# Joining a GNN kernel's neighbour-sum stage to the stage before it, with earlier score weights and packed tile numbers

## The chip, the cores and the metric

The program runs on one core of one Trainium2 chip. A core has TensorE (PE; its weight loads are listed apart as PEld), VectorE (DVE), ScalarE (ACT), GpSimd (POOL) and SyncE (SP), each with an instruction queue of its own, and 16 DMA engines. The metric is the device time of one execution in microseconds; less is better.

## The reference, cut to what matters

A graph of 625 nodes has 20,625 directed edges (10,000 drawn ones, each in both directions, and a self-loop per node), sorted by `dst`. Four stages run on its 625x128 node table, each followed by a residual and a layer norm:

```python
x = layernorm(x + sage_pool_2_layers(x, src, dst))
x = layernorm(x + segment_sum(x[src], dst))     # "propagation"
x = layernorm(x + gat_3_layers(x, src, dst))    # 4, 4 and 1 heads
x = layernorm(x + moe_3_layers(x, src, dst))
# sage layer: h = relu(x @ Wp.T + bp); agg = segment_max(h[src], dst)
#             out = x @ Ws.T + agg @ Wn.T + b
# gat layer:  xp = x @ W; s = sum(xp * a_src); d = sum(xp * a_dst) per head
#             softmax over a node's edges of leaky_relu(s[src] + d[dst])
```

## The kernel before, in words

The nodes are T = 5 tiles of P = 125. Every stage is a function that opens a block, in which each engine has a program of its own, and all engines meet at the end of a block before any goes on. The order within an engine is the order of its code; semaphores tie the engines.

`adjacency` counts the edges into the dense matrix `count_t` (dst tile, 5 x 625), which later stages use. The edges lie in 165 chunks of 125, five chunks (RING) to a group, 33 groups. Since they are sorted by `dst`, a group meets one tile of destination nodes, or two, so that VISITS = 37 (group, tile) visits cover all (STEPS = 185 chunk visits). For each chunk DVE writes `onehot` (125x625, source node of each edge; `one_hot`, L553), and per visit `dst_hot` (destination node; by DVE at L557 for even visits, by ACT at L406 and L410 for odd ones). PE multiplies the two into the PSUM rows of the visit's tile (`count_visit`: a matmul of 500 columns at L471 and one of 126 at L473). The tile is only known at run time: DVE works it out per visit, `tile_of`, and copies it to the int32 row `tile_reg`; PE reads that number into a register at the start of each visit (`value_load`, L467) and forms the PSUM addresses from it. The loop of both engines turns once per two visits (odd one, then even one). `onehot` has five slots; slot k is written for visit v+1 only once PE has used it for visit v (`onehot_used`). Meanwhile ACT's queue has started two broadcast DMAs of about 5 MB each (`src_all`, `keep_all`, L390 and L391), and SP's queue the store of the first pooled rows (L334). L496, L414 and L587 to L589 end the stage.

`sage` runs the two SAGE layers. Per layer, 33 groups of 625 edges go through one-hot matmuls (L844) or row gathers (L1031), a running maximum on DVE (L1106), transposes back (L854) and stores to DRAM (L1001, L1004); at the end POOL gathers one row per node (L1041), PE transposes it (L881), ACT copies it (L971) and PE adds the neighbour product (L779 in layer 0, L781 in layer 1). Between the layers DVE has `floor_counts` (L1144 to L1152) and then layer 1's first one-hots (L1097); it next waits for the new pooled rows (`split_parts`, L1113). After layer 1 DVE has `scale_counts` (L1159), the sum at L1172, the score weights (L1178 and L1181: six products of a GAT weight matrix with an attention vector, `att_prod`, and six sums over columns into the last columns of `w_gat`), and then per tile the residual sum and the norm's statistics (L1184, L1186, L1188), one square root on ACT (L981), a reciprocal (L159) and five normalised tiles `xa` (L162).

`propagate` is a block of its own. SP starts seven DMAs of MoE weights and biases. PE forms for each source tile s the sum over destination tiles d of `count_t[d, s].T @ xa[d]` in bank s (L1213, the loop over s outside: each bank is finished before the next is begun). DVE follows with L1226, L1228 and L1230 per tile, ACT with L1220, DVE with L159 and L162 into `xb`.

`gat` begins with five transposes of `xb` (L1344), two ACT copies (L1440, L1442) into `x_t`, and the first layer's features `x @ w_gat` (L1356); DVE and ACT take scores and features (L1519, L1520, L1447), PE spreads the first head's row (L1369), runs 12 matmuls whose result nobody reads (`keep_warm`, L1376), and the attention steps start. `moe` follows and takes the second half of the time.

## Time and profile before

| what | value |
|---|---|
| median of 3 runs | 833.59 us (833.28 to 840.45) |
| the profiled execution | 830.26 us |
| its span, first to last instruction | 828.3 us |
| busy in the span: PE, DVE, ACT, POOL | 726.3 us (88%), 588.9 us (71%), 446.8 us (54%), 170.1 us (21%) |
| mean granted TensorE clock, of 2.4 GHz | 0.95 |

The span leaves out 1.96 us of the execution that lie around it. A busy share is an average over stages with different limits, so it doesn't tell what an edit in one stage is worth; the timeline of that stage does. In the timeline rows the first number is the start, the second how long the piece took, `xN` how many instructions were merged, and the bracket the idle time of that engine just before, with what ended it. An fp32 matmul appears as two instructions.

### The profile page before, as it was taken

The page shows a single profiled execution, that of the slowest core. Times are in us where ns is not written, and L with a number is a line of the kernel's source. Part 1 is how long each engine was busy: PE and PEld are TensorE (multiplying, and loading weights), DVE is VectorE, ACT ScalarE, POOL GpSimd, SP SyncE. Part 2 cuts the span into 40 slices and gives each one's busy share as a digit, 9 for nine tenths or more (in the row PEclk, how much of TensorE's full clock was granted, in tenths as well). Part 3 has the DMA queues.
Part 4 walks back from the last instruction along what each step waited for, and adds up shares of the span by engine and source line. Part 5 has one row for each costly group of instructions (what it writes and reads, how often), then busy time and mean ns, then how long its engine had stood idle before and what let it go on. Part 6 is the DMA issues. An engine that isn't in the chain of part 4 may idle for free. (4 is left out here: it accounts for less than half of the span.)

```text
span 828.3 us, 14523 instructions
## 1 busy us (share of the span) xinstructions
PE 726.3 (88%) x4697; PEld 635.4 (77%) x4698; DVE 588.9 (71%) x1185; ACT 446.8 (54%) x710; POOL 170.1 (21%) x154
## 2 busy tenths in 40 slices
PE   5778699999889999668989986999999999999995
PEld 4455499898689898457868865788977899778985
DVE  6799888887578887747968975675557654666444
ACT  0566477765357765318858863365352635435451
POOL 8000077771358881400000000000000000000000
PEclk9999989999699999568999998999999999999999
DMA  7943135564235564250000000301113012010100
GB/s 123 222 149 133 41 75 141 144 147 117 64 78 144 147 152 119 63 202 26 2 1 1 1 1 1 101 2 52 51 52 101 0 51 101 3 47 0 51 0 15
DMA packets 69523, 60.56 MB, mean 73 GB/s; under 512 B 11157, under 2 KB 63526, under 8 KB 69102
## 3 DMA queue, kind: packets, MB, share of 16 engines
q1 hardware_dynamic: 58604, 41.43, 17.7%
q10 hardware_dynamic: 1404, 10.91, 4.6%
q0 software_dynamic: 9472, 7.67, 4.4%
q8 instruction: 24, 0.39, 0.2%
q14 instruction: 19, 0.16, 0.1%
HBM read 37.70 MB, written 22.16 MB: 72 GB/s over the span
## 5 line engine op out<-in xcount | busy, mean ns | idle before, releaser
L844 PE MATMUL psum<-src_hot,parts 125*128 125x312 f32 (+1 forms) x920 | 145.6, 313 | 14.8 <-DVE running L1106 12.7
L844 PEld LDWEIGHTS psum<-src_hot,parts 125*128 125x128 f32 x920 | 135.1, 191 | 19.0 <-DVE running L1106 10.3
L1106 DVE TENSOR_TENSOR_SCAN running<-keep_all,running,psum 128x625 f32<-128x625 f32 (+1 forms) x64 | 96.8, 1512 | 27.2 <-PE psum L854 16.4
L1031 POOL DMA_INDIRECT res<-pooled_rows,src_index x50 | 67.2, 1344 | 112.2 <-issue 97.1
L2027 DVE TENSOR_TENSOR hidden_lo<-hidden_row,hidden_hi 128x640 fp32r<-128x640 f32 x48 | 39.6, 824 | 67.5 <-ACT hidden_row L1946 67.5
L1097 DVE TENSOR_SCALAR src_hot<-src_all,node_col 125x626 fp32r (+1 forms) x163 | 82.7, 567 | 5.8 <-PE psum L844 5.4
L1946 ACT ACTIVATE hidden_hi<-psum,b_strong 128x640 fp32r<-128x640 f32 x48 | 38.1, 794 | 86.7 <-PE psum L1734 86.7
L956 ACT COPY rows<-psum 125x640 f32<-125x640 f32 x66 | 45.0, 681 | 63.9 <-PE psum L854 56.6
L1734 PE MATMUL psum<-w_hi,hidden_hi 128*128 128x256 f32 x240 | 70.6, 294 | 7.5 <-DVE hidden_lo L2027 7.5
L471 PE MATMUL psum<-onehot,dst_hot 125*125 125x500 bf16 x185 | 57.5, 396 | 14.9 <-DVE onehot L553 14.0
L1031 POOL DMA_INDIRECT got<-pooled_rows,src_index x50 | 66.2, 1325 | 17.8 <-issue 14.0
L1734 PE MATMUL psum<-w_lo,hidden_hi 128*128 128x256 f32 x240 | 67.8, 283 | 0.0
L1734 PE MATMUL psum<-w_hi,hidden_lo 128*128 128x256 f32 x240 | 67.7, 282 | 0.0
L553 DVE TENSOR_SCALAR onehot<-node,visit_ends 125x625 bf16<-125x625 f16 x185 | 58.0, 382 | 7.7 <-PE psum L473 7.4
L1734 PE MATMUL psum<-agg_hi,w_hi 128*128 128x320 f32 x192 | 62.1, 323 | 0.2
L1734 PE MATMUL psum<-agg_lo,w_hi 128*128 128x320 f32 x192 | 59.3, 309 | 0.0
L1734 PE MATMUL psum<-agg_hi,w_lo 128*128 128x320 f32 x192 | 59.3, 309 | 0.0
L933 ACT ACTIVATE agg_t<-src_all,minus_col 125x625 f16 (+1 forms) x67 | 52.2, 815 | 8.1 <-PE psum L844 6.2
L1402 PE MATMUL psum<-feats,prob_t 125*125 125x65 f32 (+1 forms) x450 | 55.3, 270 | 1.4 <-DVE prob_t L1544 1.3
L1734 PEld LDWEIGHTS psum<-w_hi,hidden_hi 128*128 128x128 f32 x240 | 45.8, 191 | 12.0 <-issue 10.8
L1402 PEld LDWEIGHTS psum<-feats,prob_t 125*125 125x125 f32 x450 | 52.7, 188 | 2.3 <-DVE prob_t L1544 2.1
L938 ACT ACTIVATE src_hot<-agg_t,ones 125x625 fp32r<-125x625 f16 x67 | 52.3, 813 | 1.4
(289 smaller groups left out, 1575.8 us busy)
## 6 DMA issues: line engine op xcount, KB each, us to landing
max_rows<-rows SPq DMA_DIRECT2D x66, 280.0 KB
w_raw<-in_L_gnn_strong_W SPq DMA_DIRECT2D x24, 512.0 KB, 4.2
keep_all<-keep_row ACTq DMA_DIRECT2D x1, 5156.2 KB
src_all<-src_row ACTq DMA_DIRECT2D x1, 5035.4 KB
w_raw<-in_L_gnn_weak_W SPq DMA_DIRECT2D x6, 512.0 KB, 4.1
max_rows<-rows SPq DMA_DIRECT2D x66, 32.5 KB
b_weak<-in_L_gnn_weak_b SPq DMA_DIRECT2D x1, 1500.0 KB
res<-pooled_rows,src_index POOLq DMA_INDIRECT x50
```

Source lines behind the costliest of these rows:

```text
L471: nc.tensor.matmul(psum[0:P, ds(tile * 512, WIDE)], lhs, onehot[:, k, 0, 0:WIDE], start=False, stop=False, skip_group_check=True)
L553: return nc.vector.tensor_scalar(onehot[:, k, side, 0:N], node[:, :], column, None, ALU.is_equal)
L844: last = nc.tensor.matmul(messages(n, hi)[:, lo:hi], parts[:, part, s, :], src_hot[:, h % 2, s, lo:hi], start=k == 0, stop=k == 2 * T - 1)
L933: last = nc.scalar.activation(distance[:, t - (T - 2), :], g.src_all[:, ds(group * N, N)], ACT.Abs, bias=g.minus_col[:, t - (T - 2):t - (T ...
L938: last = nc.scalar.activation(src_hot[:, h % 2, t, 0:N], distance[:, t - (T - 2), :], ACT.Relu, bias=g.ones[0:P, 0:1], scale=-1.0)
L956: nc.scalar.copy(rows[:, n % 2, :, :].rearrange("p j f -> p (j f)"), turned_rows(n)).then_inc(rows_copied, 1)
L1031: pool.indirect_dma_start(out=got[q % 2][:, j, :], out_offset=None, in_=g.pooled_rows[layer], in_offset=bass.IndirectOffsetOnAxis(ap=g.src ...
L1097: last = nc.vector.tensor_scalar(src_hot[:, h % 2, t, :], g.src_all[:, ds(group * N, N + 1)], g.node_col[:, t:t + 1], None, ALU.is_equal)
L1106: nc.vector.tensor_tensor_scan(running[:, n % 2, :], g.keep_all[:, ds(group * N, N)], taken(n), 0.0 if first else running[:, (n + 1) % 2, ...
L1402: last = nc.tensor.matmul(sum_at(layer, s), prob_t[:, k % 2, j * P:(j + 1) * P], feats_of(layer)[:, j, h, :], start=j == 0, stop=j == T - 1)
L1734: last = nc.tensor.matmul(to, lefts[i], rights[j], start=start and n == 0, stop=stop and n == 2)
L2027: nc.vector.tensor_tensor(hidden_lo[:, m, :], hidden_row[:, n % 2, :], hidden_hi[:, m, :].bitcast(F32), ALU.subtract).then_inc(hidden_lo_r ...
```

## The change

Three edits.

1. Edge counting: DVE packs the tile numbers of visits 1 to 36 four to an integer, 3 bits each, by three short instructions in place of one copy (`packed`, `tile_reg`). PE's loop turns once per four visits: one `value_load` at its head, then a shift and a mask in registers for each visit. Visit 0 uses tile 0 with no load.
2. The score weights move from behind layer 1 to between the layers, behind `floor_counts` and ahead of layer 1's first one-hots.
3. `propagate` is gone as a block. Its PE, ACT and DVE work stands at the end of `sage`; d (a source tile of the products) is now the outer loop, so that the products of tile d are issued as soon as `xa[d]` is normalised and all five banks stay open to the last d. Eight unread matmuls stand ahead of the products and four behind them, into bank 7. The five transposes of `xb` and their copies to `x_t` also stand in `sage`, tile by tile, in banks 5, 6, 7, 0, 1, with one copy each. SP's seven DMAs now start with `gat`.

```diff
@@ adjacency @@
+        tile_reg = sb("tile_reg", [1, VISITS // PACKED], I32)
+        packed = sb("packed", [1, 2, VISITS // PACKED])
...
-                def count_visit(v, parity, pair):
+                def count_visit(v, tile, parity, pair):
                     pe.wait_ge(dst_hot_ready_s if parity else dst_hot_ready_v, pair + 1)
-                    tile = pe.value_load(tile_reg[0:1, ds(v, 1)], min_val=0, max_val=T - 1)
                     for k in range(RING):
                         pe.wait_ge(onehot_ready, v * RING + (k + 1))
...
-                    count_visit(0, 0, 0)
-                    with pe.Fori(0, VISITS // 2) as i:
-                        count_visit(i * 2 + 1, 1, i)
-                        count_visit(i * 2 + 2, 0, i + 1)
+                    count_visit(0, 0, 0, 0)
+                    with pe.Fori(0, VISITS // PACKED) as i:
+                        tiles = pe.value_load(tile_reg[0:1, ds(i, 1)], min_val=0, max_val=8 ** PACKED - 1)
+                        for n in range(1, PACKED + 1):
+                            count_visit(i * PACKED + n, (tiles >> (3 * (n - 1))) & 7, n % 2, i * (PACKED // 2) + n // 2)
...
-                nc.vector.tensor_copy(tile_reg[:, :], tile_of[0:1, :].rearrange("p (v k) -> p v k", k=RING)[:, :, 0]).then_inc(tiles_ready, 1)
+                digits = tile_of[0:1, RING:].rearrange("p (i n k) -> p n i k", n=PACKED, k=RING)
+                nc.vector.scalar_tensor_tensor(packed[:, 0, :], digits[:, 3, :, 0], 8.0, digits[:, 2, :, 0], ALU.mult, ALU.add)
...
@@ sage, tensor, behind both layers @@
+                for _ in range(8):
+                    nc.tensor.matmul(g.bank(7)[0:P, 0:WIDE], g.ident_bf[0:P, 0:P], some, start=True, stop=True)
+                for d in range(T):
+                    pe.wait_ge(g.normalised, 1 + d + 1)
+                    for s in range(T):
+                        last = nc.tensor.matmul(g.bank(s)[0:P, 0:D], g.count_t[:, d, s * P:(s + 1) * P], g.xa[:, d, :],
+                                                start=d == 0, stop=d == T - 1)
+                        if d == T - 1:
+                            last.then_inc(summed, 1)
+                for _ in range(4):
+                    nc.tensor.matmul(g.bank(7)[0:P, 0:WIDE], g.ident_bf[0:P, 0:P], some, start=True, stop=True)
+                for t in range(T):
+                    pe.wait_ge(g.normalised, (T + 1) + 1 + t + 1)
+                    nc.tensor.transpose(g.bank((5 + t) % 8)[:, 0:P], g.xb[:, t, :], g.ident[0:P, 0:P]).then_inc(g.xb_turned, 1)
@@ sage, scalar @@
+                for k in range(2):
+                    act.wait_ge(g.mean_ready, T * (k + 1))
...
+                for t in range(T):
+                    act.wait_ge(g.xb_turned, t + 1)
+                    nc.scalar.copy(g.x_t[:, 0, t * P:(t + 1) * P], g.bank((5 + t) % 8)[:, 0:P]).then_inc(g.xb_t_ready, 1)
@@ sage, vector @@
                     if layer == 0:
                         floor_counts()
+                        score_weights()
...
-                dve.wait_ge(g.gat_loaded, 16 * 12)
-                for i, (kt, h, c) in enumerate(GAT_SHAPES):
...
                 g.normalise(g.res, g.xa, 0)
...
+                for t in range(T):
+                    dve.wait_ge(summed, 2 * T + t + 1)
...
+                dve.wait_ge(g.std_ready, 2)
+                g.normalise(g.res, g.xb, 1)
@@ propagate: the whole function goes; gat @@
+            @block.sync
+            def _(sp):
+                g.load_weak(sp, 0)
+                g.load_strong(sp, 0, 0)
+                g.load_strong(sp, 0, 1)
...
-                for t in range(T):
-                    ins = nc.tensor.transpose(g.wide(SUM)[:, t * P:(t + 1) * P], g.xb[:, t, :], g.ident[0:P, 0:P])
...
-                act.wait_ge(x_turned, 1)
-                nc.scalar.copy(g.x_t[:, 0, 0:WIDE], g.wide(SUM)[:, 0:WIDE]).then_inc(x_t_ready, 4)
```

On PE, in the counting loop, an even visit of the program before stands so (an ISA row is a register step or a wait; REGISTER_ALU is arithmetic in registers):

```order
L466 REGISTER_ALU
L467 ISA [waits dst_hot_ready_v]
L467 TENSOR_LOAD tile_reg
L467 ISA x2
L469 ISA
L471 ISA [waits onehot_ready]
L471 MATMUL psum<-onehot,dst_hot 125x500
L473 ISA
L473 MATMUL psum<-onehot,dst_hot 125x126
```

and the same place, second visit of the four, in the changed one:

```order
L470 REGISTER_ALU
L472 ISA [waits dst_hot_ready_v]
L474 REGISTER_ALU [waits onehot_ready]
L474 REGISTER_ALU
L474 ISA
L474 MATMUL psum<-onehot,dst_hot 125x500
L476 ISA
L476 MATMUL psum<-onehot,dst_hot 125x126
```

The load TENSOR_LOAD with its two ISA rows has left the visit, and two register steps have come; one load stands at the head of the four visits, ahead of these rows.

On DVE, behind layer 1, ahead of the residual sums, the program before has (`x_t` is the space of `att_prod`; the last three of the six pairs of score weights are shown):

```order
L1178 TENSOR_TENSOR x_t<-w_gat,att 128x512 [waits dve_chain]
L1181 TENSOR_REDUCE w_gat<-x_t 128x2x4 [waits dve_chain]
L1178 TENSOR_TENSOR x_t<-w_gat,att 128x2x128 [waits dve_chain]
L1181 TENSOR_REDUCE w_gat<-x_t 128x2 [waits dve_chain]
L1178 TENSOR_TENSOR x_t<-w_gat,att 128x2x128 [waits dve_chain]
L1181 TENSOR_REDUCE w_gat<-x_t 128x2 [waits dve_chain]
L1184 TENSOR_TENSOR res<-psum,xa 125x128 [waits sage_summed,dve_chain]
L1186 BN_STATS ln_stats<-res 125x6 [waits added]
L1188 BN_AGGR ln_mv<-ln_stats 125x2 [waits stats_ready]
```

and the changed one:

```order
L1201 TENSOR_TENSOR count<-count,psum 125x625 [waits count_ready,degree_spread]
L1201 TENSOR_TENSOR count<-count,psum 125x625 x4
L1215 TENSOR_TENSOR log_count<-log_count,far 125x3125 [waits log_ready]
L1219 TENSOR_TENSOR res<-psum,xa 125x128 [waits sage_summed,dve_chain]
L1221 BN_STATS ln_stats<-res 125x6 [waits added]
L1223 BN_AGGR ln_mv<-ln_stats 125x2 [waits stats_ready]
L1219 TENSOR_TENSOR res<-psum,xa 125x128 [waits sage_summed]
L1221 BN_STATS ln_stats<-res 125x6 [waits added]
```

The residual sums now come straight behind L1215, the old L1172; all twelve score-weight instructions stand before layer 1 instead.

On PE, from the last neighbour product of `sage` to the first features, before:

```order
L781 MATMUL psum<-w_sage,agg_t 125x128 [waits agg_ready]
L895 UNCONDITIONAL_BRANCH
L1209 UNCONDITIONAL_BRANCH [waits barrier_Pool_Activation_PE_DVE_SP_release]
L1213 MATMUL psum<-xa,count_t 125x128 x25
L1201 UNCONDITIONAL_BRANCH
L1340 UNCONDITIONAL_BRANCH [waits barrier_Pool_Activation_PE_DVE_SP_release]
L1344 MATMUL psum<-ident,xb 128x125 [waits gat_loaded]
L1344 MATMUL psum<-ident,xb 128x125 x4
L1356 MATMUL psum<-w_gat,x_t 125x264 [waits gat_x_t_ready] x5
```

and changed, from the third d on (ahead of it stand L909, the eight unread matmuls, and the products of the first two d):

```order
L913 MATMUL psum<-xa,count_t 125x128 [waits normalised]
L913 MATMUL psum<-xa,count_t 125x128 x4
L913 MATMUL psum<-xa,count_t 125x128 [waits normalised]
L913 MATMUL psum<-xa,count_t 125x128 x4
L913 MATMUL psum<-xa,count_t 125x128 [waits normalised]
L913 MATMUL psum<-xa,count_t 125x128 x4
L918 MATMUL psum<-ident_bf 125x500 x4
L921 MATMUL psum<-ident,xb 128x125 [waits normalised] x5
L757 UNCONDITIONAL_BRANCH
L1350 UNCONDITIONAL_BRANCH [waits barrier_Pool_Activation_PE_DVE_SP_release]
L1361 MATMUL psum<-w_gat,x_t 125x264 [waits xb_t_ready,gat_loaded]
L1361 MATMUL psum<-w_gat,x_t 125x264 [waits xb_t_ready] x4
```

One of the two meeting points (barrier) is gone, each tile's five products have a wait of their own, and the transposes stand ahead of the meeting point.

## Rows read from the trace of the kernel before

**Rows 1.** The waits, 30 to 98 us: who waited for whom, us in total, times, longest.
```profile
DVE onehot L553 <- PE psum L473: 3.1, 17, 0.3
```

**Rows 2.** The timeline of the counting loop: first even visit, one turn, last even visit.
```profile
29.21 1.55 DVE L553 TENSOR_SCALAR onehot<-node,visit_ends 125x625 bf16<-125x625 f16 x5
...
60.65 1.55 DVE L553 TENSOR_SCALAR onehot<-node,visit_ends 125x625 bf16<-125x625 f16 x5
61.74 0.42 PE L471 MATMUL psum<-onehot,dst_hot 125*125 125x500 bf16 x1 [0.28 <-DVE onehot L553]
62.37 1.57 DVE L553 TENSOR_SCALAR onehot<-node,visit_ends 125x625 bf16<-125x625 f16 x5 [0.16 <-PE psum L473]
63.85 0.81 DVE L557 TENSOR_TENSOR dst_hot<-node,visit_dst 125x625 bf16<-125x625 f16 x1
63.86 0.42 PE L471 MATMUL psum<-onehot,dst_hot 125*125 125x500 bf16 x1 [0.55 <-DVE onehot L553]
...
96.03 1.56 DVE L553 TENSOR_SCALAR onehot<-node,visit_ends 125x625 bf16<-125x625 f16 x5
98.49 0.22 PE L473 MATMUL psum<-onehot,dst_hot 125*125 125x126 bf16 x1
```

**Rows 3.** One source line, L473: the register steps (min, median, max ns).
```profile
L473 PEldq FUSED_REGOPS  x37: 55/60/65, 25.2 to 97.2; - x37
```

**Rows 4.** SP's waits, 60 to 110 us, at the end of `adjacency`.
```profile
SPq L310 <- DMA pooled_rows<-adj_pool_n: 70.5, 1, 70.5
SPq L310 <- PEq L310: 7.4, 1, 7.4
```

**Rows 5.** The timeline between the SAGE layers.
```profile
221.91 1.19 POOL L1041 DMA_INDIRECT xb<-max_rows,run_end  x1 [0.30 <-issue]
225.95 0.41 PE L881 MATMUL psum<-ident,xb 125*128 125x125 f32 x1
228.13 0.45 DVE L1113 TENSOR_SCALAR parts<-xb 125x128 fp32r<-125x128 f32 x2 [9.08 <-ACT xb L951]
```

**Rows 6.** The timeline behind layer 1, to the products of `propagate`.
```profile
339.02 3.41 DVE L1172 TENSOR_TENSOR log_count<-log_count,far 125x3125 f32<-125x3125 f32 x1
339.74 3.74 POOL L1041 DMA_INDIRECT xb<-max_rows,run_end  x1 [0.30 <-issue]
345.29 1.19 POOL L1041 DMA_INDIRECT xb<-max_rows,run_end  x1 [0.30 <-issue]
348.98 1.35 PE L781 MATMUL psum<-w_sage,agg_t 128*125 128x128 f32 x4
349.03 0.29 DVE L1184 TENSOR_TENSOR res<-psum,xa 125x128 f32<-125x128 f32 x1
351.94 0.26 DVE L1184 TENSOR_TENSOR res<-psum,xa 125x128 f32<-125x128 f32 x1
353.35 1.37 DVE L162 TENSOR_SCALAR xa<-res,ln_mv,ln_rstd 125x128 f32<-125x128 f32 x5
355.26 8.24 PE L1213 MATMUL psum<-xa,count_t 125*125 125x128 f32 x50 [4.93 <-PEq L748]
```

**Rows 7.** The same timeline further on: two last residual sums, `xb`, first features.
```profile
362.45 0.29 DVE L1226 TENSOR_TENSOR res<-psum,xa 125x128 f32<-125x128 f32 x1 [0.26 <-PE psum L1213]
363.54 0.29 DVE L1226 TENSOR_TENSOR res<-psum,xa 125x128 f32<-125x128 f32 x1 [0.26 <-PE psum L1213]
364.97 1.37 DVE L162 TENSOR_SCALAR xb<-res,ln_mv,ln_rstd 125x128 f32<-125x128 f32 x5
368.25 4.76 PE L1356 MATMUL psum<-w_gat,x_t 128*125 128x264 f32 x10 [0.52 <-ACT x_t L1440]
```

**Rows 8.** Windows: length, busy of PE, PEld, DVE, ACT, POOL, clock, DMA share, GB/s.
```profile
359.00:360.00 1.00, 1.00 (x7) 1.00 (x6) 0.10 (x1) 0.00 (x0) 0.00 (x0) 0.50 1.08 387
361.00:362.00 1.00, 1.00 (x11) 1.00 (x11) 0.59 (x2) 0.00 (x0) 0.00 (x0) 1.00 1.06 371
```

**Rows 9.** The timeline of `gat`: its 12 unread matmuls.
```profile
376.40 4.20 PE L1376 MATMUL psum<-ident_bf 125*125 125x500 bf16 x12 [1.88 <-ACT feats L1447]
```

More of the change, by code:

```diff
@@ L203, in build @@
             g.w_raw = ex("w_raw", [FULL, 3, EXPERT])
-            propagate(nc, g)
             gat(nc, g)
@@ L1152, in floor_counts, with score_weights @@
                     chain.link(nc.vector.reciprocal(g.recip_deg[:, :], g.recip_deg[:, :]))
+                def score_weights():
+                    dve.wait_ge(g.gat_loaded, 16 * 12)
+                    for i, (kt, h, c) in enumerate(GAT_SHAPES):
+                        for side in range(2):
+                            to = att_prod[:, 0:kt, 0:h * c]
+                            chain.link(nc.vector.tensor_tensor(to, g.w_gat[i][:, :, 0:h * c],
+                                                               g.att[i][:, side, :].unsqueeze(1).broadcast_to([FULL, kt, h * c]), ALU.mult))
+                            at = h * c + side * h
+                            chain.link(nc.vector.tensor_reduce(g.w_gat[i][:, :, at:at + h], to.rearrange("p k (h c) -> p k h c", h=h), AX.X, ALU.add))
                 def scale_counts():
@@ L1190, in _ @@
                 g.normalise(g.res, g.xa, 0)
-                g.dve_links = chain.done
-def propagate(nc, g):
-    with ExitStack() as ctx:
-        def sem(name):
-            return ctx.enter_context(nc.semaphore(name))
-        summed = sem("prop_summed")
-        with nc.Block() as block:
-            @block.sync
-            def _(sp):
-                g.load_weak(sp, 0)
-                g.load_strong(sp, 0, 0)
-                g.load_strong(sp, 0, 1)
-                sp.dma_start(g.b_weak[:, :, :], g.a["L3_gnn_weak_b"].rearrange("l e f -> l (e f)").partition_broadcast(P)).then_inc(g.b_weak_loaded, 16)
-            @block.tensor
-            def _(pe):
-                for s in range(T):
-                    for d in range(T):
-                        last = nc.tensor.matmul(g.bank(s)[0:P, 0:D], g.count_t[:, d, s * P:(s + 1) * P], g.xa[:, d, :],
-                                                start=d == 0, stop=d == T - 1)
-                    last.then_inc(summed, 1)
-            @block.scalar
-            def _(act):
-                act.wait_ge(g.mean_ready, T + T)
-                nc.scalar.activation(g.ln_std[:, :], g.ln_mv[:, :, 1], ACT.Sqrt, bias=g.eps[0:P, 0:1]).then_inc(g.std_ready, 1)
-            @block.vector
-            def _(dve):
                 for t in range(T):
-                    dve.wait_ge(summed, t + 1)
+                    dve.wait_ge(summed, 2 * T + t + 1)
                     nc.vector.tensor_tensor(g.res[:, t, :], g.bank(t)[0:P, 0:D], g.xa[:, t, :], ALU.add).then_inc(g.added, 1)
@@ L1232, in _ @@
                 g.normalise(g.res, g.xb, 1)
+                g.dve_links = chain.done
 def gat(nc, g):
```

33 lines of the change are left out of this document (17 added, 16 removed).

## The prediction

> **What bounds the kernel now.** I read the waits first, then the timeline of each stretch that the change touches, then the windows for the clock. The last stage, half of the time, isn't touched, so only four stretches count, and each has a limit of its own.
>
> In the counting loop VectorE (DVE) sets the pace. A turn is two visits; from the first even visit to the last the loop takes 96.03 - 29.21 = 66.8 us for 17 turns, 3.93 us each [rows 2]. In a turn DVE makes five one-hots (60.65 to 62.37, 1.72 us), five more (62.37 to 63.85, 1.48 us) and a `dst_hot` (0.72 us). The two groups of five are the same work, and the first is 0.24 us longer since the next one-hot waits for PE [rows 2]; that wait occurs 17 times [rows 1]. PE is late there because it begins the even visit at 61.74, though its first one-hot, begun at 60.65, has long been there: what holds PE is the load of the tile number. So PE isn't the bound, but its late start costs DVE a wait per turn, and at the end PE finishes (98.49 + 0.22 = 98.71) 1.12 us behind DVE (96.03 + 1.56 = 97.59).
>
> Between the layers DVE is idle for 9.08 us until the new rows come [rows 5]. Behind layer 1 DVE is the bound for a while: the sum at L1172 ends at 339.02 + 3.41 = 342.43, the residual sums begin at 349.03, and between them lie only the score weights, 6.6 us. PE's last neighbour product is done at 348.98 + 1.35 = 350.33, while the last residual sum starts at 351.94 [rows 6].
>
> In `propagate` PE is the bound. The products start 0.54 us after `xa` is done (354.72 to 355.26) [rows 6]; the last sum starts at 363.54 and the features at 368.25 [rows 7]. For the first five microseconds the granted clock is 0.50, the lower level of 1.2 GHz, and from 361 it is 1.00, 2.4 GHz [rows 8]. At the higher level five products take 363.54 - 362.45 = 1.09 us, 0.218 each [rows 7], so 0.436 at the lower.
>
> **The change part by part.**
>
> *Packed tile numbers.* A load goes from three visits in four; two register steps come, of 0.06 us each [rows 3]. PE gained at most 0.28 us a visit by losing the whole gap at 61.74, and the even visits need 0.24 to free DVE. The four-visit head still has its load, but it stands ahead of an odd visit, where the gap is already 0.55 us today and DVE waits for nothing, since a `dst_hot` gives PE 0.72 us there [rows 2]. DVE's turn becomes 1.48 + 1.48 + 0.72 = 3.68 us, and 17 x 0.24 = 4.1 us go. PE then follows DVE closely, and behind the last one-hot only one chunk is left, about 0.45 us (a matmul of 0.42 and the step to it) in place of 1.12: 0.7 us. Together 4.8 us. Bounds: nothing if PE stays late, 5.8 if the five also run closer than today. The added small DVE instructions, some 0.3 us, lie before the first visit, where PE comes later than DVE anyway: cost nothing. What is late next is the DMA behind the loop: SP sees the pooled rows stored 7.4 us before all engines meet [rows 4], so it covers the 4.8 with 2.6 to spare.
>
> The Trainium skill, "DMA: Bandwidth & Descriptors", in its table of latency facts gives a floor of about 600 ns for a `tensor_load`. The trace has gaps of 0.28 and 0.55 us ahead of visits that hold one [rows 2], so it agrees in size at best. By the page 27 loads less would be an estimate of 16 us of PE time; the sum stays with DVE's 4.1, for PE doesn't pace the loop.
>
> *Score weights.* Moved, 6.6 us of DVE come into 9.08 us of idle time [rows 5]: cost nothing, 2.5 us of cover left. If the cover were gone, it would be up to 6.6. Behind layer 1 the residual sums follow PE: they need (351.94 - 349.03) / 4 = 0.73 us each [rows 6], the fourth product is done near 349.8, and the last sum starts at 350.5, 1.4 us earlier. So `xa` begins at 351.9 and its first tile is there at 352.2.
>
> The Trainium skill, "SBUF — State Buffer", section "Who interferes with whom", says that a DVE instruction with two SBUF inputs contends with a GpSimd instruction that reads SBUF. The trace agrees where DVE has a long one: the gather issued at 339.74 beside L1172 took 3.74 us [rows 6], against 1.19 for others [rows 5]. Where it has short ones it doesn't show: the gather at 345.29, beside the score weights, took 1.19 [rows 6].
>
> *The join.* PE's queue now has eight unread matmuls of 500 columns behind the last neighbour product. At 1.2 GHz that is 500 / 1200 = 0.42 us each, 3.3 us: 350.3 to 353.6; twelve of the kind took 4.20 us, part of them at each level [rows 9]. They delay the products behind `xa`'s first tile (352.2) by 1.4 us, but the products still start 1.6 us earlier than now. In the trace PE began at 355.26 and the clock was up between 360 and 361, some 5 us on [rows 6, 8]. Counted from 350.3 it comes at about 355.0, so that (355.0 - 353.6) / 0.436 = 3 products run at the lower level and 22 at the higher, and PE ends at 353.6 + 1.4 + 22 x 0.218 = 359.8. Now all banks finish together: the first is ready 4 x 0.218 before the end, at 358.9, and DVE's five sums, hidden till now, are exposed: the last starts at 358.9 + 4 x 0.73 = 361.8, against 363.54. Gain 1.7 us; this is why so much faster products give so little. Behind it, `xb` is done at 366.34 today and the features start 1.91 us later [rows 7]: meeting point 0.5, five transposes, a copy of four tiles. With tiles turned as they come, one transpose and one copy, some 0.65 us, and the meeting point of 0.54 are left: 0.7 us less. The join with the score weights gives 2.4 us. Bounds: a loss of 1.5 (clock low throughout, below) and a gain of 4.8 (the clock stays up into the features). SP's seven DMAs start 10 us later, with over 100 us to their first use; hidden.
>
> Sum: 4.8 + 1.7 + 0.7 = 7.2 us. The profiled execution goes from 830.26 to 823.1. That execution was 3.3 us under the median of 833.59, so the median goes to 826.4.
>
> **The rivals.**
>
> *The clock is up for the features.* They take 4.76 us at the lower level [rows 7]; at the higher, half: 2.4 us more, 824.0. For it: PE now has products, four unread matmuls and transposes right ahead. Against: DVE's sums and the norm leave it idle for some 3 us between them.
>
> *The clock comes late.* The 25 products take 25 x 0.436 = 10.9 us, to 364.5; the first bank is ready at 362.8 and the last sum starts at 365.7, 2.2 us later than today in place of 1.7 earlier: 830.3. For it: before `propagate` the clock was 0.50 although PE worked in between. Against: in `gat` twelve such matmuls and the work behind them brought it up.
>
> *DVE's wait stays,* since the register steps and the multiplications behind them hold PE as the load did: 4.1 us don't come, 830.5. Against it are 0.12 us of steps for a load of 0.28 or more.
>
> *The gathers between the layers are held up.* The last is issued at 221.91 + 1.19 = 223.1; the one in layer 1 needed 2.2 us from its end to its transpose, so this one is there at 225.3 and used at 225.95 [rows 5]: 0.6 us of slack. If four gathers each wait for a product of 0.43 to 0.7 us, 1.9 us are lost: 828.3. The page on SBUF speaks for this one, the gather at 345.29 against it.
>
> *PE becomes the bound of the counting loop,* the case on the other side. A visit takes PE 63.86 - 61.74 - 0.55 = 1.57 us apart from its gap [rows 2]. It decides when the gaps of four visits bring PE over DVE's present 2 x 3.93 = 7.86 us by more than the 2.4 / 9 us that the join gives back, that is at 0.46 us a visit. If each visit kept the full 0.55 and paid four register steps of 0.06 besides, four visits would be 4 x 2.36 = 9.4 us, 9 x 1.6 = 14 us more in all, less 2.4: 845. Against it: the longer gap goes with the load and the loop's head, and both are left once in four.
>
> *The loop's gain is eaten by the DMA.* If the pooled rows landed over 2.6 us later than now, the engines would wait for them, at the limit the whole 4.8: 831.2.
>
> **How the numbers follow.** A difference of 1% (8.3 us) is about what a measurement of this kernel can tell from none. Chances: forecast 0.52 (826.4; its own range 824 to 828.5, from half a microsecond to a whole one on each of the three terms and the point where the clock rises), clock up for the features 0.18, clock late 0.10, DVE's wait stays 0.08, gathers 0.06, PE the bound 0.04, DMA 0.02. Faster by over 1% means below 825.3: the features' rival and a good third of the forecast, 0.38. Slower by over 1% is the case on the other side with a little of two others going wrong together, 0.05. The rest, 0.57, is within 1%. The range takes in the late clock and the staying wait on one side, the clock in the features with a full 5.8 in the loop on the other: 822 to 831.
>
> **What would show it.** Right: an even visit's one-hots followed by the odd ones without idle time, a turn of 3.7 us, and PE ending half a microsecond behind DVE; DVE still idle, some 2.5 us, ahead of L1113's successor; unread matmuls of 0.42 us and a clock of 1.00 two or three products after them; five residual sums in a row at 0.73 us. Wrong: DVE idle in front of odd one-hots, gathers between the layers of over 1.7 us, a clock of 0.50 in most products, or a total gain under 3 or over 11 us.

## The result, and the profile after

| what | before | changed |
|---|---|---|
| median of 20 runs each | 838.27 us (828.86 to 844.32) | 832.51 us (822.90 to 836.86) |
| the profiled execution, its span | 830.26, 828.3 us | 827.53, 825.7 us |
| ratio of the times | | 0.994, 95% interval 0.991 to 0.997 |

An execution over 1.5% above the fastest of its kernel counts as slow, and the ratios here and below leave slow ones out and compare on one chip, so they are not quotients of the medians shown. By the ratio the changed kernel is 0.6% faster, by 5 us; the medians lie 5.8 us apart. The forecast was 7.2 us, 0.9%. The median that was given for it, 826.4, and its range of 822 to 831 miss the measured 832.51. The kernel before moved as well: 833.59 us in its first three runs, 838.27 in twenty.

Now the stretches one by one. First the counting loop, which was to turn once in 3.68 us without a wait on VectorE (DVE). The timeline of the changed kernel, with TensorE's (PE's) rows at the two loop heads (the other PE rows and ACT's are left out here and below where a fence shows single rows):

```profile
54.35 0.81 DVE L566 TENSOR_TENSOR dst_hot<-node,visit_dst 125x625 bf16<-125x625 f16 x1
54.59 0.42 PE L474 MATMUL psum<-onehot,dst_hot 125*125 125x500 bf16 x1 [0.87 <-DVE onehot L562]
55.21 3.22 DVE L562 TENSOR_SCALAR onehot<-node,visit_ends 125x625 bf16<-125x625 f16 x10
58.34 0.81 DVE L566 TENSOR_TENSOR dst_hot<-node,visit_dst 125x625 bf16<-125x625 f16 x1
59.06 3.02 DVE L562 TENSOR_SCALAR onehot<-node,visit_ends 125x625 bf16<-125x625 f16 x10
61.99 0.80 DVE L566 TENSOR_TENSOR dst_hot<-node,visit_dst 125x625 bf16<-125x625 f16 x1
62.24 0.42 PE L474 MATMUL psum<-onehot,dst_hot 125*125 125x500 bf16 x1 [0.86 <-DVE onehot L562]
62.86 0.39 DVE L562 TENSOR_SCALAR onehot<-node,visit_ends 125x625 bf16<-125x625 f16 x1
```

The reader should compare starts, not idle times. From `dst_hot` to `dst_hot` one turn takes 3.99 us (54.35 to 58.34), the next 3.65 (58.34 to 61.99), and so on in turn: 3.82 on the mean, against 3.93 [rows 2]. The short turn is the forecast one. The long one follows PE's loop head (the branch and the load), which stands ahead of the odd visits at 54.59 and 62.24. It loses 0.14 us behind `dst_hot` (54.35 to 55.21 is 0.86, against 0.72 at 58.34) and 0.20 within the ten one-hots (3.22 against 3.02). Such short waits hardly appear in the table of waits. Here is DVE's line of it for 30 to 94 us, where [rows 1] had 17 waits of DVE (us in total, times, longest):

```profile
DVE onehot L562 <- PE psum L476: 0.6, 2, 0.3
```

What the head consists of is seen on PE's queue (L490 is the loop's branch, L491 the load; min, median, max ns; 40 to 90 us):

```profile
L491 PEldq TENSOR_LOAD <-tile_reg x6: 298/299/309, 45.9 to 84.0; - x6
L491 PEldq FUSED_REGOPS  x6: 151/151/151, 46.2 to 84.4; - x6
L490 PEldq COMPARE_BRANCH  x6: 207/208/212, 45.5 to 83.6; - x6
```

Between the layers DVE's idle time is down from 9.08 us [rows 5] to 1.15, so the score weights fitted. The gathers beside them took 1.2 us each (one of five is shown):

```profile
219.30 1.19 POOL L1072 DMA_INDIRECT xb<-max_rows,run_end  x1 [0.30 <-issue]
219.59 0.43 DVE L1191 TENSOR_TENSOR x_t<-w_gat,att 128x256 f32<-128x256 f32 x1
227.54 0.23 DVE L1144 TENSOR_SCALAR parts<-xb 125x128 fp32r<-125x128 f32 x1 [1.15 <-ACT xb L976]
```

Behind layer 1 (compare [rows 6, 7]):

```profile
349.34 1.35 PE L790 MATMUL psum<-w_sage,agg_t 128*125 128x128 f32 x4
350.48 3.54 PE L909 MATMUL psum<-ident_bf 125*125 125x500 bf16 x8
350.76 0.26 DVE L1219 TENSOR_TENSOR res<-psum,xa 125x128 f32<-125x128 f32 x1
352.16 1.37 DVE L164 TENSOR_SCALAR xa<-res,ln_mv,ln_rstd 125x128 f32<-125x128 f32 x5
353.82 5.95 PE L913 MATMUL psum<-xa,count_t 125*125 125x128 f32 x50
359.00 0.29 DVE L1228 TENSOR_TENSOR res<-psum,xa 125x128 f32<-125x128 f32 x1 [5.47 <-PE psum L913]
361.91 0.26 DVE L1228 TENSOR_TENSOR res<-psum,xa 125x128 f32<-125x128 f32 x1
```

and its windows (columns as in [rows 8], the clock third from the end):

```profile
354.00:355.00 1.00, 1.00 (x9) 1.00 (x8) 0.00 (x0) 0.00 (x0) 0.00 (x0) 0.76 0.00 0
366.00:367.00 1.00, 1.00 (x3) 0.78 (x4) 0.00 (x0) 0.00 (x0) 1.00 (x1) 0.50 0.11 17
```

The last residual sum of layer 1 starts at 350.76 (forecast 350.5), `xa` at 352.16 (351.9), the products end at 359.77 (359.8), and the five residual sums stand in a row, 0.73 us apart, the last at 361.91 (361.8). The features start at 365.97 and run at 1.2 GHz, as before. This part came out as worked.

The last thing to see is at the start, where nothing was changed. Before, ScalarE (ACT) began its pooled activations at 21.84 us; in the changed kernel:

```profile
20.98 1.55 DVE L562 TENSOR_SCALAR onehot<-node,visit_ends 125x625 bf16<-125x625 f16 x5
25.02 0.70 ACT L398 ACTIVATE parts<-psum 125x640 fp32r<-125x640 f32 x1 [10.78 <-DMA keep_row<-zero]
26.37 1.09 PE L434 MATMUL psum<-zero 1*125 1x500 bf16 x2 [8.46 <-ACT adj_pool_n L399]
28.53 0.91 DVE L562 TENSOR_SCALAR onehot<-node,visit_ends 125x625 bf16<-125x625 f16 x2 [5.99 <-PE psum L476]
```

DVE's first one-hots are there at 21, and then it waits 6 us: for PE, which clears the banks only once ACT has read them, and ACT's queue waits for the small edge rows to land in DRAM. ACT began its activations 3.2 us later than in the trace of before, and the first counting matmul came 2.4 us later (27.61 against 25.17). The kernels below start with the same code and have it anywhere from 23.6 to 28.7, so I take it for chance. In this pair of traces it took more than the loop gave: PE's last counting matmul ends at 99.44, against 98.71 before.

### The profile page after: what moved, and what is told of

It is laid out like the page before. It is cut to its first block and busy times, and to the rows that moved or that the text cites. A ratio compares the mean times of both kernels' runs of the same rounds, so it can differ in the third digit from the quotient of the medians.

```text
span 825.7 us, 14465 instructions
## 1 busy us (share of the span) xinstructions
PE 728.0 (88%) x4709; PEld 636.4 (77%) x4710; DVE 589.0 (71%) x1187; ACT 448.1 (54%) x713; POOL 168.8 (20%) x154
## 5 line engine op out<-in xcount | busy, mean ns | idle before, releaser
L853 PE MATMUL psum<-src_hot,parts 125*128 125x312 f32 (+1 forms) x920 | 145.7, 314 | 14.6 <-DVE running L1137 12.8
L853 PEld LDWEIGHTS psum<-src_hot,parts 125*128 125x128 f32 x920 | 135.1, 191 | 18.8 <-DVE running L1137 10.4
```

Source lines behind the costliest of these rows:

```text
L853: last = nc.tensor.matmul(messages(n, hi)[:, lo:hi], parts[:, part, s, :], src_hot[:, h % 2, s, lo:hi], start=k == 0, stop=k == 2 * T - 1)
```

## The experiments

All traces are read at the same places: the first counting matmul; a turn of the loop, as the mean of the sixteen between PE's starts of visit 4 and visit 36; the stretch from the start of the last neighbour product (L790 or L781) to the first features; and the last stage, `moe`, from its first transpose to the first output matmul, whose code is the same everywhere.

| kernel | first count | turn | to features | `moe` | median (runs) | ratio to before (95%) |
|---|---|---|---|---|---|---|
| before | 25.2 | 3.93 | 18.33 | 306.3 | 838.27 (20) | |
| changed | 27.6 | 3.82 | 15.70 | 306.1 | 832.51 (20) | 0.994 (0.991 to 0.997) |
| changed, again | 27.3 | 3.82 | 15.66 | 306.1 | 828.53 (6) | 0.989 (0.983 to 0.994) |
| packing alone | 26.5 | 3.83 | 17.85 | 313.1 | 829.59 (6) | 0.990 (0.985 to 0.994) |
| weights alone | 27.3 | 3.92 | 16.79 | 306.2 | 836.45 (12) | 0.996 (0.993 to 1.000) |
| all but packing | 28.7 | 3.93 | 15.77 | 313.9 | 837.73 (12) | 0.995 (0.990 to 0.999) |
| two numbers each | 26.9 | 3.82 | 14.90 | 306.1 | 825.7 (1) | |
| six numbers each | 23.6 | 3.78 | 14.87 | 306.1 | 823.2 (1) | |
| heads before even visits | 26.9 | 3.74 | 15.08 | 306.2 | 831.5 (10) | 0.992 (0.988 to 0.997) |
| without the eight | 26.2 | 3.82 | 16.70 | 315.7 | 834.58 (1) | |
| early activations | 21.5 | 3.81 | 15.75 | 306.2 | 824.38 (6) | 0.989 (0.983 to 0.995) |
| both | 21.7 | 3.75 | 15.28 | 306.2 | 828.35 (6) | 0.985 (0.978 to 0.992) |
| both, SyncE spreads | 21.7 | 3.75 | 15.98 | 317.4 | 827.75 (6) | 0.985 (0.979 to 0.990) |

The kernel before, run again beside these sets, had medians of 837.26 to 839.14. The turns agree within 0.02 us wherever the loop is the same, while the medians of six runs scatter by more than the parts are worth: packing alone has a lower one than the changed kernel's twenty, and all but packing has 837.73, no lower than the 837.26 of the kernel before beside it. So the parts are judged by the traces, one of each kernel.

### Packing alone

The kernel before with the packed tile numbers and nothing else.

```diff
-                    tile = pe.value_load(tile_reg[0:1, ds(v, 1)], min_val=0, max_val=T - 1)
...
+                        tiles = pe.value_load(tile_reg[0:1, ds(i, 1)], min_val=0, max_val=8 ** PACKED - 1)
```

> The kernel before with the packed tile numbers alone. Theory A (the load at the loop's head costs more than the loads that went: in the changed kernel's trace the turns alternate between 3.65 and 4.00 us): mean turn 3.8 us, the loop from its first matmul to its last 71.5 to 72 us against 73.5 before, gain of the whole 1.5 to 3 us, ratio about 0.997. Theory B (the prediction; that trace was unlucky): turn 3.68 us, gain 4.8 us, ratio 0.994. Theory C (packing is worth nothing, all of the gain is the join's): loop 73.5 us, ratio 1.000.

The turn is 3.83, as in the whole change. From the first to the last counting matmul it takes 71.7 us, as in the other three traces with the same loop and start (71.6 to 71.7), against 73.3, 73.7 and 73.7 in the three with the old one: 1.9 us less on the mean. The loop was to give 4.8. Theory A has it.

### Weights alone

```diff
                     if layer == 0:
                         floor_counts()
+                        score_weights()
```

> The kernel before with the score weights alone moved between the layers. Theory A (idle time covers them): VectorE is still idle over 1 us ahead of the new rows, the residual sums follow TensorE, xa comes 1.2 to 1.6 us earlier: ratio 0.998. Rival (the gathers between the layers are held up by the two-input products, or the one-hots come late): layer 1 begins up to 1.9 us later, ratio 1.000 to 1.001.

To the features it takes 16.79 us, against 18.33 and 17.85 in the two kernels with the weights behind layer 1: 1.3 us less than their mean. The idle time covered the weights, but barely: DVE waited only 0.30 us for the new rows, where over 1 us was expected. With the weights between the layers it is 0.21 to 1.47 us in ten traces and 4.59 in one (all but packing); with them behind layer 1 it is 9.08 and 7.25.

### All but packing

The changed kernel with the counting loop of before.

> The changed kernel with the kernel before's counting loop: score weights and join, no packing. Theory A: the stretch from the last gathered tile's transpose to the first features is 2.6 us shorter than before (16.9 against 19.5), ratio 0.996 to 0.997, and with the packing run it adds up to the whole change. Rival (the join's gain depends on where the clock rises): the stretch differs by 2 us or more between this run and the changed kernel's.

15.77 us to the features, 1.0 less than with the weights alone. Weights and join together give 2.3 to 2.4 us where 2.4 were forecast.

### Two and six tile numbers to an integer

```diff
-    PACKED = 4
+    PACKED = 2
```

The code that packs is written for any number, with one short DVE instruction less than there are numbers.

> The changed kernel with two tile numbers to an integer, so that the loop of TensorE (PE) turns once per two visits and its head (branch and load) stands ahead of every odd visit: 18 heads and 18 loads, against 9 of the changed kernel and 18 heads with 36 loads before. Chain theory: what a head costs is a fixed time from the last one-hot before it to PE's first matmul behind it (1.62 us in both traces), and DVE waits only where this chain comes later than its own work; worked through with the durations of the trace (one-hot 0.293 apart, dst_hot 0.72, one-hot ready to free again 0.62) it gives 3.81 us a turn here, as good as the changed kernel's measured 3.82, since in the changed kernel a head costs 0.33 and a turn without one nothing. Rival, each load has a price: 36, 18 and 9 loads would give 3.93, 3.86 and 3.82. Second rival, each head costs the same 0.34 over 3.65: 3.99, slower than before.

> The changed kernel with six tile numbers to an integer: 6 heads and 6 loads. Chain theory: two turns in three have no head and take 3.65 us, one takes 3.95 to 3.99: mean 3.76, and the loop is about 1 us shorter than that of the changed kernel (3.82). Rival, each load has a price of 0.11/27 of a turn: 3.81, no difference to see.

Measured 3.82 and 3.78, where the chain theory has 3.81 and 3.76. With twice the loads and heads the loop is no slower; a price per load (3.86) or per head (3.99) would have shown. At six numbers the mean alone decides less, since a price per load gives 3.81 there; the turns one by one do. The rows with six numbers (PE's rows only at the head):

```profile
54.20 0.81 DVE L568 TENSOR_TENSOR dst_hot<-node,visit_dst 125x625 bf16<-125x625 f16 x1
57.85 0.80 DVE L568 TENSOR_TENSOR dst_hot<-node,visit_dst 125x625 bf16<-125x625 f16 x1
61.50 0.80 DVE L568 TENSOR_TENSOR dst_hot<-node,visit_dst 125x625 bf16<-125x625 f16 x1
61.71 0.42 PE L474 MATMUL psum<-onehot,dst_hot 125*125 125x500 bf16 x1 [0.87 <-DVE onehot L564]
62.33 3.27 DVE L564 TENSOR_SCALAR onehot<-node,visit_ends 125x625 bf16<-125x625 f16 x10
65.52 0.81 DVE L568 TENSOR_TENSOR dst_hot<-node,visit_dst 125x625 bf16<-125x625 f16 x1
```

Two turns of 3.65 us and one of 4.02. With a head in every turn, at two numbers, they are all alike:

```profile
57.32 0.81 DVE L568 TENSOR_TENSOR dst_hot<-node,visit_dst 125x625 bf16<-125x625 f16 x1
57.38 0.42 PE L474 MATMUL psum<-onehot,dst_hot 125*125 125x500 bf16 x1 [0.86 <-DVE onehot L564]
58.04 3.19 DVE L564 TENSOR_SCALAR onehot<-node,visit_ends 125x625 bf16<-125x625 f16 x10
61.14 0.81 DVE L568 TENSOR_TENSOR dst_hot<-node,visit_dst 125x625 bf16<-125x625 f16 x1
```

PE now comes only 0.06 us after `dst_hot` begins, as DVE was already held back in the turn ahead.

### The heads ahead of even visits

```diff
+                    def several(i, visits):
+                        tiles = pe.value_load(tile_reg[0:1, ds(i, 1)], min_val=0, max_val=8 ** PACKED - 1)
+                        for n in range(visits):
+                            count_visit(i * PACKED + (2 + n), (tiles >> (3 * n)) & 7 if n else tiles & 7, n % 2, i * (PACKED // 2) + (1 + n // 2))
+
                     count_visit(0, 0, 0, 0)
-                    with pe.Fori(0, VISITS // PACKED) as i:
...
+                    count_visit(1, pe.value_load(tile_reg[0:1, VISITS // PACKED:VISITS // PACKED + 1], min_val=0, max_val=T - 1), 1, 0)
+                    with pe.Fori(0, (VISITS - 2) // PACKED) as i:
+                        several(i, PACKED)
+                    several((VISITS - 2) // PACKED, (VISITS - 2) % PACKED)
```

Visits 34 to 36 follow the loop with a load of their own; the packing on DVE (not shown) is changed to match.

> The changed kernel with the heads moved: the groups of four visits begin at visit 2 in place of 1, so that each head (branch and load) stands ahead of an even visit, behind DVE's dst_hot, and visit 1 and the last three stand outside the loop. Same number of visits, one load more. Chain theory: from the last one-hot of the odd visit PE needs the same fixed 1.62 us, but DVE has 0.72 us of dst_hot to do there, so the next one-hots wait 0.15 us in place of 0.33: a turn with a head 3.79, mean 3.72 against 3.82, 1.8 us less over 18 turns. Rival, that the head's 0.33 us is paid wherever it stands: 3.82. The original prediction's picture (heads cost nothing ahead of odd visits, 0.24 ahead of even ones) would make it slower than 3.82.

```profile
56.35 0.80 DVE L576 TENSOR_TENSOR dst_hot<-node,visit_dst 125x625 bf16<-125x625 f16 x1
59.99 0.80 DVE L576 TENSOR_TENSOR dst_hot<-node,visit_dst 125x625 bf16<-125x625 f16 x1
61.65 0.42 PE L474 MATMUL psum<-onehot,dst_hot 125*125 125x500 bf16 x1 [0.85 <-DVE onehot L572]
63.84 0.80 DVE L576 TENSOR_TENSOR dst_hot<-node,visit_dst 125x625 bf16<-125x625 f16 x1
```

The turn is 3.74: a head now costs 0.2 us (3.64 and 3.85) in place of 0.34. From the first to the last counting matmul it takes 69.6 us, 2.1 less than in the four traces above. Of these, 1.3 us are the loop's from visit 4 on; the other 0.8 lie ahead of visit 4, where this trace has fewer long matmuls (6 against 10 or 11; they are described under "Both"), and I don't count it as the heads'. The picture of the prediction, in which a head is free ahead of odd visits and not ahead of even ones, is the wrong way round: it costs more ahead of odd ones.

### Without the eight unread matmuls

```diff
-                for _ in range(8):
-                    nc.tensor.matmul(g.bank(7)[0:P, 0:WIDE], g.ident_bf[0:P, 0:P], some, start=True, stop=True)
```

> The changed kernel without the eight unread matmuls ahead of the propagation products (the output is unchanged). In the changed kernel PE works without a pause from 350.5 and the clock rises at about 354.5; the products take 353.8 to 359.8. Theory A, the clock rises some 4 us after PE's work resumes: PE is now idle until the first normalised tile at 352.2, the clock rises at about 356.6, ten products run at 1.2 GHz and fifteen at 2.4: 4.3 + 3.3 = 7.6 us, end 360.0, so the stretch from the last neighbour product to the features stays within 0.5 us of 15.7. Theory B, the clock rises at the same point without them: five products slow, twenty fast, end 358.9, the stretch 0.9 us shorter. Theory C, it doesn't rise during the products: 25 x 0.436 = 10.9 us, end 363.3, the stretch 3.5 us longer.

```profile
351.18 8.20 PE L911 MATMUL psum<-xa,count_t 125*125 125x128 f32 x50 [1.87 <-DVE xa L164]
```

```profile
355.00:356.00 1.00, 1.00 (x6) 1.00 (x6) 0.00 (x0) 0.00 (x0) 0.00 (x0) 0.50 0.00 0
356.00:357.00 1.00, 1.00 (x10) 1.00 (x9) 0.00 (x0) 0.00 (x0) 0.00 (x0) 0.85 0.00 0
```

The granted clock is 0.50 up to 356 and rises to 2.4 GHz between 356 and 357, 5 us after the products began, so the products took 8.20 us in place of 5.95, and the stretch 16.70 in place of 15.70. Theory A had the mechanism and half a microsecond too little. The eight take PE 3.3 us and hold the products up by 1.3, and they give 1.0 us net in this pair. It is one trace without them: in the nine traces with the join and the eight the stretch is 14.87 to 15.98, so that the gain may lie anywhere from 0.7 to 1.8 us. At the short end, 14.9 with two and six numbers, the clock was up from the first product on.

### ACT's two pooled activations ahead of its wait

```diff
-                act.wait_ge(g.rows_written, 48)
-                act.dma_start(g.src_all[:, 0:E], g.src_row.partition_broadcast(P)).then_inc(g.edges_spread, 16)
...
                 act.wait_ge(pooled, 1)
...
                 nc.scalar.activation(pool_n[:, :, :].rearrange("p t f -> p (t f)"), sums, ACT.Relu).then_inc(pool_ready, 1)
+                act.wait_ge(g.rows_written, 48)
+                act.dma_start(g.src_all[:, 0:E], g.src_row.partition_broadcast(P)).then_inc(g.edges_spread, 16)
...
```

> The changed kernel with ScalarE's two pooled activations (L398, L399) moved ahead of its wait for the small edge-row DMAs, so that TensorE's counting no longer waits for those. Theory D (the start of the loop is set by when those DMAs land, 21.8 us in the profile before and 25.0 in the profile after): the first counting matmul comes at 20 to 22 us in place of 27.6, and the whole is 4 to 6 us faster than the changed kernel: ratio to before 0.988 to 0.990. Rival (the broadcasts, 10 MB, land at about 94 us and then hold the end of the stage): the gain is under 2 us, ratio about 0.993.

```profile
16.87 0.70 ACT L395 ACTIVATE parts<-psum 125x640 fp32r<-125x640 f32 x1 [2.76 <-PE psum L459]
21.45 0.65 PE L474 MATMUL psum<-onehot,dst_hot 125*125 125x500 bf16 x1 [2.14 <-DVE onehot L562]
25.47 0.67 PE L474 MATMUL psum<-onehot,dst_hot 125*125 125x500 bf16 x1 [1.18 <-ACT dst_hot L414]
```

The first count is 2 to 7 us earlier than in the kernels without it, and the first gather matmuls of `sage` on PE (L853; called the first gathers here and below, as in the expectations) start at 100.6 us in place of 105.2 and 105.0 in the two traces of the changed kernel. Some 1.2 us are lost again ahead of visit 1 (25.47), whose `dst_hot` ACT forms only behind the two broadcasts. The ratio of 0.989 is what was forecast, but the changed kernel's second set has 0.989 too; the gain is seen in the traces: the span without the last stage is 515.4 us, against 519.6 and 518.8.

### Both, and the broadcasts on SyncE

> Both improvements on the changed kernel together: ScalarE's two pooled activations ahead of its wait for the small edge rows in DRAM, and the heads of the counting loop ahead of even visits. Theory, the two add up: first counting matmul at about 21.5 us, whenever those rows land (25.2 to 28.7 us in the kernels without it, 21.45 with it), turn 3.75, start of the first SAGE gathers 1.7 us earlier than the 100.63 of the early activations alone: 98.9; nothing behind it changes. Rival: the store of the pooled rows, which landed at 92.7 us there and 4.7 us ahead of the meeting point, lands later and holds the end of the stage: 100.6 as without the heads moved. Of the whole time a median within 822 to 832, since the untouched last stage takes 306 us in some executions and 313 to 316 in others.

The first gathers start at 101.1, not at 98.9. Neither the sum nor the rival was right: the pooled rows landed 6.0 us before the meeting point. The turn is 3.75 as expected, but ACT came to visit 1's `dst_hot` 1.1 us later than above and PE to visit 1 at 26.32. From the first count to visit 4 it takes 12.0 us, against 10.9 above and 9.2 in the changed kernel, and that spends what the loop gave. Part of that is this wait, and part is PE's pace (the first line gives min, median and max ns of all 185; the second is a window):

```profile
L474 PE MATMUL psum<-onehot,dst_hot x185: 374/377/669, 21.7 to 94.7; 125*125 125x500 bf16 x185
26.00:28.00 2.00, 1.68 (x7) 1.16 (x8) 0.62 (x2) 1.74 (x6) 0.00 (x0) 1.00 1.51 428
```

The first counting matmuls of 500 columns take 0.62 to 0.67 us in every trace, the later ones 0.37 to 0.42, though the clock shown is 1.00 throughout. There are 8 of the long ones in the kernel before, 11 and 10 in the changed kernel, 12 above and 16 here. Why it is so, and why the number differs, no run shows.

```diff
-                act.wait_ge(g.rows_written, 48)
-                act.dma_start(g.src_all[:, 0:E], g.src_row.partition_broadcast(P)).then_inc(g.edges_spread, 16)
...
+                sp.wait_ge(g.rows_written, 48)
+                sp.dma_start(g.src_all[:, 0:E], g.src_row.partition_broadcast(P)).then_inc(g.edges_spread, 16)
...
```

> The same with one more edit: the wait for the edge rows and the two 5 MB broadcasts behind it move from ScalarE's queue to SyncE's, behind the store of the pooled rows. ScalarE can then form visit 1's dst_hot at once. With the early activations alone PE began visit 1 at 25.47 us, 2.1 us behind the end of visit 0 at the earliest, since ScalarE's dst_hot came late behind the two DMA issues. Theory: visit 1 begins at about 23.4, the counting loop ends some 2 us earlier, and the first SAGE gathers start at 97.0. The pooled rows land early, being ahead of the broadcasts. Rival: the broadcasts, whose last packets ended at 89 to 91 us, become what the first gathers wait for, and nothing is gained over the kernel without this edit (98.9).

```profile
20.53 1.56 ACT L410 ACTIVATE distance<-node,minus_dst 125x125 f16<-125x125 f16 x5 [2.27 <-issue]
22.13 0.82 ACT L414 ACTIVATE dst_hot<-distance,ones 125x625 bf16<-125x625 f16 x1
23.16 3.74 SPq L340 DMA_DIRECT2D src_all<-src_row  x1
```

ACT's `dst_hot` is done at 22.95 and PE begins visit 1 at 24.44 without a wait for it, 1 us later than expected, since visit 0 is made of long matmuls. The gathers start at 98.5 (expected 97.0), 2.6 us before those without this edit and 6.7 and 6.5 before the changed kernel's; the broadcasts don't hold them. Both last kernels have a ratio to before of 0.985. Against the changed kernel's second set on the same chip (828.53) their medians are only 0.2 and 0.8 us lower, with runs spread over 14 us. That they beat it is seen in the traced spans without the last stage (514.5 and 512.8 us, against 518.8) and not in the medians.

### The changed kernel again

> The changed kernel itself once more, for a second trace of it and for its level beside the two above on one chip. If the turn of its counting loop (3.82) and the stretch from the last neighbour product to the features (15.7) are its own, they come out within 0.05 and 0.9 us of that (the clock's rise may fall elsewhere), while the first counting matmul may lie anywhere from 25 to 29 us and the last stage at 306 or 313 to 316 us. If these two were chance as well, they move too.

Turn 3.82, 15.66 us to the features: both came out again as in the first trace.

## Why the prediction was right and wrong

**The level, wrong.** The step that failed is "that execution was 3.3 us under the median of 833.59, so the median goes to 826.4". The median of three runs was taken for the level. With a level of 838.27 the forecast gain of 7.2 us would have made it 831.1, so 4.7 of the 6.1 us by which 826.4 missed are the level's; the other 1.4 are the gain's, the next part. Where the traces differ most is the last stage. It took 306.1 to 306.3 us in nine of the thirteen traces and 313.1 to 317.4 in four, with code that is the same in all. The first 60 us of it, in the changed kernel and in the one with packing alone:

```profile
506.40:566.40 60.00, 56.38 (x296) 45.26 (x297) 36.55 (x64) 24.64 (x38) 0.99 (x4) 0.93 0.11 36
```

```profile
508.00:568.00 60.00, 54.78 (x256) 42.85 (x257) 32.76 (x60) 24.42 (x38) 0.99 (x4) 0.85 0.10 36
```

The granted clock is 0.93 in the one and 0.85 in the other, and 256 matmuls are done in place of 296. At the 6.2 matmuls a us of the rest of the stage the missing 40 are 6.5 of the 7 us between the two. That the runs without a trace spread over 829 to 844 us for the same reason is inferred. What decides which of them an execution gets was not tried and stays open. A range that held only the sizes of the edits had no room for it.

**The loop, mechanism half right, 1.9 us for 4.8.** The even visits are free of DVE's wait, as forecast. The step that failed is "it stands ahead of an odd visit, where the gap is already 0.55 us today and DVE waits for nothing, since a `dst_hot` gives PE 0.72 us there". The idle time on PE was not the measure; the time from DVE's last one-hot ahead of the head to PE's first matmul behind it is. Before, the five even one-hots from 60.65 end at 62.20 and PE starts at 63.86, 1.66 us later [rows 2]. After, the fifth of the ten from 59.06 (0.293 apart, 0.38 long) ends at 60.61 and PE starts at 62.24, 1.63 later. PE's queue runs ahead of its matmuls: it passes the wait for that one-hot as soon as it is there (the branch comes at 60.76), and its register steps, branch and load take this time in both kernels. Before, DVE itself waited 0.24 us in it, and its `dst_hot` began when PE did (63.85 and 63.86), so 0.72 us was just enough for PE's first chunk (0.62 from its start to the next one-hot, 62.24 to 62.86). With that wait gone DVE is 0.24 us ahead, PE 0.25 us behind `dst_hot`, and the wait is back in another place. One head then costs 0.34 us: 0.14 there, and 0.20 at the end of the next five one-hots. The second part I read as DVE's own loop branch, here in the turn with a head and in the one without:

```profile
L574 DVEq COMPARE_BRANCH  x1: 56/56/56, 56.4 to 56.4; - x1
L574 DVEq COMPARE_BRANCH  x1: 56/56/56, 59.4 to 59.4; - x1
```

The first comes 0.5 us before the odd one-hot at 56.87, and the fifth even one-hot starts 0.49 us before that one in place of 0.29; the second comes over 1 us before its odd one-hot. DVE's queue, held by PE's late chunks, has no lead to hide the branch. That reading is inferred, not tested by itself; the sum of 0.34 and its dependence on where the head stands are shown by the kernels with two and six numbers and with even heads. The chain's constants were read from the changed kernel and then gave 3.81, 3.76 and 3.72 for two numbers, six and even heads, ahead of those runs; measured 3.82, 3.78 and 3.74. The end of the loop gave less too: DVE's last one-hot ends at 98.70 and PE at 99.44, 0.74 us, where 0.45 was forecast: PE follows a one-hot's start by 0.72 us, and the last chunk takes its time behind that.

The Trainium skill, "DMA: Bandwidth & Descriptors", in its table of latency facts, gives a `tensor_load` a floor of about 600 ns. The queue rows above agree better than the gaps did: a load of 0.30 us and a register step of 0.15 behind it, with some 0.1 us between such rows, are nearly 0.7. The 16 us that 27 loads less would be by that figure were rightly left out: the loop gave 1.9, since the loads that went had mostly not been in anybody's way.

**Score weights, right, with less to spare.** Covered, but with 1.15 us left where 2.5 were forecast, and 0.21 to 0.36 in four other traces. The rival with delayed gathers fell: they took 1.19 to 1.21 us beside the products of 0.43, and at most 1.58 in any kernel with the weights there. The 1.19 of [rows 5] was not the norm either: three of the five gathers between the layers took 1.49 to 1.68 us before. The one in layer 1 beside the 3.41-us sum took 3.75 us again:

```profile
339.45 3.41 DVE L1215 TENSOR_TENSOR log_count<-log_count,far 125x3125 f32<-125x3125 f32 x1
340.17 3.75 POOL L1072 DMA_INDIRECT xb<-max_rows,run_end  x1 [0.30 <-issue]
```

The Trainium skill, "SBUF — State Buffer", section "Who interferes with whom", names the pair of engines. The trace agrees for the long sum: this gather ends 1.06 us behind the sum's end, in all thirteen traces, whether it was issued 0.7 or 1.3 us behind its start. Beside the short products of the changed kernel's trace neither side is slowed. Whether the length decides or which of the two comes first, no run separates.

**The join, right.** Forecast 2.4 us with the weights, measured 2.3 to 2.4, by the steps given: the clock up soon after the first products, five exposed sums, features at 1.2 GHz. Both clock rivals fell here, though the clock may rise earlier: the stretch is 14.9 to 15.3 us in four other traces.

**The DMA, right.** The pooled rows landed 9.2 us before the meeting point (7.4 [rows 4]); even with the gathers 4.6 us earlier they landed 4.7 us before it, and in no trace less than 2.8 (six numbers).

Sum of the measured parts: 1.9 + 2.4 = 4.3 us of 7.2, and the ratio of 0.994 is 5. The traces bear it out: the span without the last stage goes from 522.1 us to 519.6 and 518.8, though counting began 2.4 and 2.1 us later, so 4.9 and 5.4 us.

## What to carry to other kernels

Where two engines follow each other through a short ring, measure a control step (branch, register load) from the last thing the other engine delivered to the first thing that comes out, not by the idle time it shows: a wait removed brings the other engine forward, and the same step then costs in a new place. Put such a step where the other engine has its own extra work to do meanwhile. And ask how far the runs of the unchanged kernel spread, before a median of three is taken as the level.

## What the runs showed of the hardware that was not expected

The last stage, with the same instructions, took from 306.1 to 317.4 us, with a granted clock of 0.93 against 0.85 in its first 60 us in the two traces compared. Behind small DMAs of edge rows, with the same code up to there, the first counting matmul started anywhere between 23.6 and 28.7 us. The first 6 to 16 counting matmuls of 500 columns took 0.62 to 0.67 us and the later ones 0.37 to 0.42, with a clock of 1.00 shown for both. A gather issued on POOL while DVE ran its 3.41-us sum of two SBUF tensors ended 1.06 us behind that sum, whenever it was issued. And two thirds fewer loop heads (18 to 6) changed a turn by only 0.04 us, while moving nine of them by one visit changed it by 0.08.
